# Moving two weight prefetches to later steps, and reordering one transfer queue, in an attention and expert-MLP kernel

## What was changed

The loads of the first two experts, both issued ahead of GpSimd's work of step 4, are issued one ahead of step 8 and one ahead of step 10. On SyncE's queue the load of the second group's output weights (1,024 KB) moves from ahead of the shared weights to behind them. No computation changes.

```diff
+EARLY_LOADS = (8, 10)
...
                 sp.wait_ge(v_mm, KT)
-                for g in range(2):
-                    sp.dma_start(wos[:, g], wo[g]).then_inc(wo_loaded[g], 16)
+                sp.dma_start(wos[:, 0], wo[0]).then_inc(wo_loaded[0], 16)
                 sp.wait_ge(unit_turned, NU)
                 sp.wait_ge(squared, REP * NU)
                 sp.wait_ge(x_turned, XB)
                 sp.dma_start(sws[:, :, :, :], sw13).then_inc(sw_loaded, 16)
                 sp.dma_start(sw2s[:, :, :], sw2).then_inc(sw_loaded, 16)
+                sp.dma_start(wos[:, 1], wo[1]).then_inc(wo_loaded[1], 16)
...
                 for s in range(STEPS):
                     g, kt = divmod(s, KT)
-                    if s == RING + 1:
-                        for e in range(E):
-                            if EXPERT_AFTER[e] < 0:
-                                load_expert(e)
+                    if s in EARLY_LOADS:
+                        load_expert(EARLY_LOADS.index(s))
                     pool.wait_ge(ph_done, s + 1)
```

## What the kernel has to compute

```python
x = x + xattn(layernorm(x), ctx)        # 1,536 keys per query: context and own sequence
#   q, k: RMS norm and rotary positions; v: plain
#   probs = softmax(q @ k.T / sqrt(128)); attn = probs @ v; return attn @ Wo.T
xt = layernorm(x).reshape(1024, 512)
scores = sigmoid(xt @ gate_w.T)         # top 2 of 8 by scores + expert_bias
routed = sum over the 2 picked experts of (silu(xe @ w1.T) * (xe @ w3.T)) @ w2.T,  xe = xt * score, bfloat16
shared = (silu(xt @ sw1.T) * (xt @ sw3.T)) @ sw2.T
x = x + shared + routed
```

## Where the time went without the edit

| | before |
|---|---|
| median of 3 runs | 239.94 us (239.11 to 240.72) |
| profiled execution, its own time | 240.82 us |
| its span on the slowest core (core 0) | 237.6 us |
| spans of the 8 cores | 233.1 to 237.6 us |
| busy: PE (TensorE matmul) | 226.0 us, 95% |
| busy: DVE (VectorE) | 175.5 us, 74% |
| busy: ACT (ScalarE) | 146.7 us, 62% |
| busy: POOL (GpSimd) | 148.8 us, 63% |
| shared loads, issue to landing | 21.0 us (1,536 KB) and 28.7 us (768 KB) |

### Profiler output for the unedited kernel

How to read it: one execution, slowest core, us unless ns; L and a number is a source line. 1 busy time by engine, 2 the same in 40 slices (tenths; PEclk the granted TensorE clock), 3 DMA queues, 4 the chain that set the end, 5 groups by cost and what they waited for, 6 DMA issues and landing times.

```text
span 237.6 us, 3536 instructions; the slowest of 8 cores (233.1 to 237.6 us)
## 1 busy us (share of the span) xinstructions
PE 226.0 (95%) x1023; PEld 168.8 (71%) x1023; DVE 175.5 (74%) x305; ACT 146.7 (62%) x421; POOL 148.8 (63%) x154
## 2 busy tenths in 40 slices
PE   7299999999999999999999989999999999999995
PEld 5088875888686858876678856777677767678663
DVE  1296899946959896897898999969994487373422
ACT  5265874686765778757666754593658666554540
POOL 1065979736976758644977779689668998510000
PEclk9769999999999999999999999999999999999999
DMA  5989510620040000002999999915999650000001
GB/s 139 253 147 363 211 44 3 220 88 3 1 177 0 0 3 0 0 0 80 297 248 201 204 176 168 231 59 91 157 147 248 151 117 3 0 0 3 0 1 44
DMA packets 6914, 25.41 MB, mean 107 GB/s; under 512 B 1392, under 2 KB 2032, under 8 KB 4976
## 3 DMA queue, kind: packets, MB, share of 16 engines
q1 hardware_dynamic: 5744, 16.54, 22.7%
q0 software_dynamic: 1152, 8.65, 22.1%
HBM read 33.58 MB, written 0.26 MB: 142 GB/s over the span
## 4 chain that ended last, share of the span: by engine, by line
PE 71%; POOL 8%; DMA 5%; DVE 5%; issue 4%; ACT 3%; SPq 3%; DVEq 0%; ACTq 0%; POOLq 0%
PE banks L501 7%; PE banks L508 7%; PE banks L505 7%; PE banks L492 6%; DMA xres<-in_x 5%; POOL work L1149 4%; PE banks L765 4%; PE banks L662 4%; PE banks L631 4%; PE banks L568 3%; PE banks L592 3%; PE banks L590 3%; PE banks L591 3%; PE banks L628 3%; PE banks L539 3%
## 5 line engine op out<-in xcount | busy, mean ns | idle before, releaser
L1149 POOL TENSOR_TENSOR work<-work_plain,work 128x512 fp32r<-128x512 f32 x48 | 61.6, 1295 | 21.4 <-ACT work L970 15.4
L967 ACT ACTIVATE work_plain<-banks 128x512 f32<-128x512 f32 x48 | 28.8, 601 | 29.9 <-DVE banks L1373 26.1
L1300 DVE TENSOR_REDUCE mx<-banks 128x1 f32<-128x512 f32 (+1 forms) x48 | 31.7, 683 | 6.8 <-PE banks L568 6.8
L970 ACT ACTIVATE work<-banks 128x512 fp32r<-128x512 f32 x48 | 28.9, 601 | 0.0
L1080 POOL TENSOR_TENSOR work_plain<-work_plain 128x512 f32<-128x512 f32 x16 | 23.6, 1478 | 7.5 <-issue 5.2
L1366 DVE TENSOR_TENSOR banks<-banks,work_plain 128x512 f32<-128x512 f32 x39 | 26.9, 690 | 1.1 <-ACT work_plain L967 0.7
L501 PE MATMUL banks<-work 128*128 128x512 f32 x92 | 26.7, 406 | 0.0
L505 PE MATMUL banks<-work 128*128 128x512 f32 x92 | 25.2, 390 | 0.0
L508 PE MATMUL banks<-work 128*128 128x512 f32 x92 | 25.2, 390 | 0.0
L1071 POOL TENSOR_TENSOR rr<-sse,mhalf 128x4 f32<-128x4 f32 x16 | 17.9, 1122 | 10.6 <-ACT sse L888 10.6
L885 ACT ACTIVATE work_plain<-banks 128x128 f32<-128x128 f32 x64 | 17.0, 292 | 11.8 <-PE banks L492 7.1
(11 more groups left out here) (165 smaller groups left out, 496.8 us busy)
## 6 DMA issues: line engine op xcount, KB each, us to landing
kv<-in_wexp POOLq DMA_DIRECT2D x5, 1088.0 KB, 17.3
work_plain<-in_wq SPq DMA_DIRECT2D x4, 1024.0 KB, 8.8
work_plain<-in_wo SPq DMA_DIRECT2D x4, 1024.0 KB, 9.6
q_plain<-in_ctxt SPq DMA_DIRECT2D x8, 256.0 KB, 3.8
work_plain<-in_sw SPq DMA_DIRECT2D x1, 1536.0 KB, 21.0
work<-in_wexp POOLq DMA_DIRECT2D x1, 1088.0 KB, 23.7
kv_plain<-in_wk SPq DMA_DIRECT2D x4, 256.0 KB, 6.1
kv_plain<-in_wv SPq DMA_DIRECT2D x4, 256.0 KB, 7.9
```

Source lines behind the costliest of these rows:

```text
L967: act.activation(p[:, s % RING], ps_s[s % RING], ACT.Exp, scale=SCALE).then_inc(p_done, 1)
L970: act.activation(ph[:, s % RING], ps_s[s % RING], ACT.Exp, scale=SCALE).then_inc(ph_done, 1)
L1149: pool.tensor_tensor(pl[:, s % RING], p[:, s % RING], ph[:, s % RING].bitcast(F32), ALU.subtract)\
L1300: dve.tensor_reduce(mx[:, g % 2, heads[0]:heads[1], c:c + 1].rearrange("p h a -> p (h a)"), ps_m[max_bank(j)][:, 0:count * n].rearrange("p ...
```

## Measured

The kernel needs nearly the same time, 0.42% less.

The kernel after takes 239.30 us (median of 22 runs) against 240.24 us for the kernel before beside it: ratio 0.9958, 95% interval 0.9940 to 0.9976. That is 1.0 us less, and by the interval 0.6 to 1.4 us less. (The 239.94 us shown earlier is the median of the first 3 runs of before.) The ratio is that of the fast runs: it leaves out two runs of the kernel after, 259.68 and 266.20 us, in which cores of one die showed a lower granted clock.

What follows compares the result with a forecast made beforehand. The prediction took TensorE together with VectorE to set the pace, held at two places by GpSimd. Its terms, 0.3 - 0.1 + 0.9 = 1.1 us less, took 239.94 us to 238.8 us, range 237.2 to 240.4 us.

Steps and rivals of the forecast that it cites:

- the shared weights landed after they were asked for: Second hold, behind ScalarE's 3.25 us wait: the shared weights would land before being asked for, gaining 0.9 us on the slowest core.
- They would land over 10 us earlier: Shared weights' transfer: without 2 MB of expert weights beside it and behind only one output weight, landing before 135.9 us.
- The hold at step 4: Two expert loads held GpSimd 1.36 us and TensorE idled 0.94 us; removing this was counted as 0.3 us gained.
- VectorE's backlog: From 116 us on, VectorE busy 5.99 and 5.85 us of 6 us windows, soon the limit again, eating much gain.
- The loads at steps 8 and 10: Each moved expert load costs GpSimd about 0.68 us, partly covered by its idle time; 0.1 us counted lost.
- The strongest way to the other side: Loads at steps 8, 10 and 13 each hold TensorE 0.68 us while VectorE's backlog eats the gains; about 241 us.

## Review

### Why the prediction was right

The forecast was 238.8 us from 239.94 us, 1.1 us less, in a range of 237.2 to 240.4 us, with 0.82 on a change within 1%. Measured were 239.30 against 240.24 us, 1.0 us less (0.6 to 1.4).

- **Main cause of the measured outcome: the shared weights landed after they were asked for, and now land before.** The forecast put 0.9 us on this. Before, ScalarE waited up to 3.25 us for them ahead of its first shared piece, GpSimd and TensorE waited behind it, and the slowest core needed 127.1 us from the mark (TensorE's first weight load that waits for GpSimd, in attention step 0) to the end; cores with no such wait needed 126.0 us, and after the change all need 126.0 us. With the expert loads moved alone the eight cores took 125.9 to 126.1 us, with the queue reordered alone 125.9 to 126.2 us: each half brings the landing forward far enough. With the weights' loads held back until GpSimd's ninth subtraction, a wait of 15.5 us made the stretch of that core 15.3 us longer.
- **They would land over 10 us earlier.** Right: 14.4 us after issue on core 0, against 28.7 us. The forecast gave the expert weights and the output weights as the reason. With only the experts' loads out of the way they landed 16.7 us after issue on one core, with only the output weights behind them 21.6 us on another. The Trainium skill, DMA: Bandwidth & Descriptors, section Issuing engines are not separate DMA queues, states that transfers started by different engines run on the same 16 DMA engines and interleave; the trace agrees, for two loads on GpSimd's queue slowed those on SyncE's.
- **The hold at step 4 was worth 0.3 us.** Too much. Its removal made VectorE's merge of the maxima (`mtop`) start 0.2 us earlier against the mark (15.22 in place of 15.43 us), and by the loads of step 13 the two kernels stood within 0.04 us. With both loads kept at step 4, TensorE still idling 0.94 us there, six of eight cores took the same 126.0 us to within 0.06. The reason given, VectorE's backlog (5.99 us of 6 busy), fits: of TensorE's 0.94 us only 0.2 us showed in VectorE's merge. No run made VectorE faster, so it stays argued.
- **The loads at steps 8 and 10 cost 0.1 us.** Small, as forecast, though not by the way named, an idle of TensorE. The load of step 8 pushed GpSimd's subtractions 0.17 us back against the mark, and VectorE's operation right behind `mtop` was held up by one of them and took 1.29 in place of 0.89 us. That used up the 0.2 us gained and 0.2 us more (the next operation started at 16.62 in place of 16.44 us); VectorE made up for it by step 13. So 0.3 - 0.1 was forecast for the two holds together, and about 0 was found.
- **The strongest way to the other side, about 241 us,** had the loads at steps 8, 10 and 13 hold TensorE for 0.68 us each. TensorE's weight load idled 0.38 us behind the one of step 8, and nothing of it reached the end.
- **Where the 1.0 us is looser than it looks.** That 1.1 us came so close to 1.0 us is in part luck. The forecast took what TensorE idled on one core, 0.9 us, as the gain of the kernel; that core lost 1.1 us by its stretch, and the kernel less. The kernel's time is that of the last core, and the cores reach the attention steps 4 us apart. In the profiled execution of before, 126.0 us on every core would have ended the last one, whose mark is at 110.97 us, at 237.0 us in place of 237.6: 0.6 us. In the second trace of before the excess on the last core was also 0.6 us. The traces thus account for the lower end of the measured interval. What the rest is, or whether there is a rest, stays open; the two half changes (expert loads alone, queue order alone), at 0.9985 and 0.9987 of before with intervals of 0.25% to either side, can't tell. Nor can the spans recorded with every run: the longest span of a core was on average 0.4 and 0.5 us shorter in the two half changes than in before, but two sets of runs of the kernel before, on one chip, differed by 0.6 us in the same average.

### What to carry to other kernels

Before moving a prefetch, look at who waits for its landing, and in what fixed order that engine serves others: a weight piece that serves the kernel's end held GpSimd and TensorE here, because ScalarE took it up between two steps of attention. Read a hold on a helper engine at a later mark, not where it happens: 0.94 us of idle in TensorE was gone some steps later, where VectorE was busy 5.99 us of 6. Before moving a piece of work of a helper, look at what it will meet: one moved from step 15 to step 20 started just ahead of a product of VectorE, and every core took 0.75 us longer. And where the cores start apart, compare them from a common mark inside the kernel: the stretches repeated to 0.1 us, while it took 22 runs of each kernel to show 1 us in the whole times.

### What the runs showed of the hardware

**The core that comes second to a load waits longer for it.** In the first trace of before the second shared load took 28.7 us on core 0 and 20.5 us on core 1, whose mark lay 3.4 us earlier; 21.4 us on core 5 and 27.8 us on core 4, 3.5 us later. The second trace has the same in the other assignment, cores 4 (mark 109.74 us) and 5 (110.69 us):

```profile
work_plain<-in_sw SPq DMA_DIRECT2D x1, 768.0 KB, 22.8
```

for core 4, and

```profile
work_plain<-in_sw SPq DMA_DIRECT2D x1, 768.0 KB, 28.3
```

for core 5. In every pair of neighbours (0 and 1, 2 and 3, 4 and 5, 6 and 7) whose marks lay over half a microsecond apart, in the two traces of the kernel before and in that with its first shared piece moved to step 20, the later core's load took longer, by 3.6 to 8.2 us. The order within the pair counts, and not how late a core is on the chip: in the trace with the moved piece core 0 (mark 109.05 us, second of its pair) took 27.8 us and core 4 (mark 109.39 us, first of its pair) 22.2 us. The wait falls on the very cores that are late already. The Trainium skill, HBM Reference, section Specifications (TRN2), states that the two cores of a pair share its memory's bandwidth; the rows fit it, and no run here took one core of a pair away.

**A VectorE operation with two inputs in SBUF ended with GpSimd's operation, not by its own length.** VectorE's product `work<-idt,mtop`, 128x512, three times per kernel took 0.69 us, with GpSimd idle. In step 9 it ran into a subtraction of GpSimd. After, core 0:

```profile
122.95 2.56 POOL L1148 TENSOR_TENSOR work<-work_plain,work 128x512 fp32r<-128x512 f32 x2
...
124.78 1.29 DVE L384 TENSOR_TENSOR work<-idt,mtop 128x512 fp32r<-128x512 f32 x1
```

Before, core 0:

```profile
123.89 2.55 POOL L1149 TENSOR_TENSOR work<-work_plain,work 128x512 fp32r<-128x512 f32 x2 [0.50 <-ACT work L970]
...
126.10 0.89 DVE L383 TENSOR_TENSOR work<-idt,mtop 128x512 fp32r<-128x512 f32 x1
```

GpSimd ended at 125.51 and 126.44 us, the product at 126.07 and 126.99 us: 0.56 and 0.55 us behind it. On all eight cores it took 1.28 to 1.30 us after and 0.89 to 0.91 us before. In the kernel before with its first shared piece moved to step 20, that piece started 0.09 us ahead of the next such product (148.25 and 148.34 us) and ended at 149.55 us; the product took 1.75 us and ended at 150.09 us, 0.54 us behind it. VectorE's additions around it, with one input in PSUM, stayed at 0.69 us. The Trainium skill, SBUF — State Buffer, section SBUF: two separate sides, states that a VectorE operation with two SBUF inputs and a GpSimd operation that reads SBUF lock one port pair for a whole instruction; the trace agrees.

**After a stop of 12 us TensorE worked at half its clock.** With the shared weights' loads held back, TensorE of core 0 idled 12 us, its granted clock fell from 1.00 to 0.50, the 1.2 GHz level, and was 0.83 in the window of 154 to 160 us. Its weight loads, 0.19 us before the stop, took 0.29 to 0.34 us in the first microseconds behind it. Between GpSimd's third and fourth shared pieces 1.8 us were lost there, on top of the 13.4 us by which the third came later than on a core without a wait, and 1.1 to 2.1 us on the eight cores. No run had such a stop at full clock, so the clock's part in this is not shown.
